# Attention with the negative row maxima as two rows of the stacked operands, in a two-layer decoder

## What was changed

The stacked operands use 48 of each 64 partitions. The change puts the maxima into the two partitions after them: in `stacked_q` these are the high and the low part of a head's negative maxima, and in `stacked_k` they are ones, which ScalarE's copy adds as a bias. The transposed scores then contract over 64 partitions, maxima included; the plain scores contract over the first 48 only. `max_split` and `maxT` shrink to 16 columns and 16 partitions. SyncE carries the maxima from `maxT` to `stacked_q` with one transfer per unit (2 partitions of 256 elements, 2 KB), eight per batch, and TensorE waits for all eight ahead of the batch's first transposed scores. `pick_head` and its matmul are gone.

```diff
--- before.py
+++ after.py
@@ -33,6 +33,7 @@
 LAG = 12
 PROBS = 6
 BLOCKS = HEADS // 2
+STACK = 3 * HD
 
 
 class Signal:
@@ -108,12 +109,12 @@
         q_high, q_low, k_high, k_low = (sba(n, [P, KT, TOK], F32R) for n in ("q_high", "q_low", "k_high", "k_low"))
         stack_q = sba("stack_q", [P, 2, 4, P], F32R)
         stack_k = sba("stack_k", [P, 2, 4, P], F32R)
-        pick_head = sba("pick_head", [P, BATCH_UNITS, P], F32R)
+        ones_rows = sba("ones_rows", [P, 1])
         V1 = sba("V1", [P, TILES, HEADS, 32])
         prob = sba("prob", [P, PROBS, 2, SEQ])
         neg_max = sba("neg_max", [P, 2, HEADS])
-        max_split = sba("max_split", [P, 2, P], F32R)
-        maxT = sba("maxT", [P, 2, SEQ], F32R)
+        max_split = sba("max_split", [P, 2, BATCH_UNITS, 2], F32R)
+        maxT = sba("maxT", [2 * BATCH_UNITS, 2, SEQ], F32R)
         outT = sba("outT", [P, 4, SEQ])
         inv_sum = sba("inv_sum", [P, 2, 2, HEADS])
 
@@ -143,7 +144,7 @@
         def attention_signals():
             return {k: signal(f"att_{k}", n) for k, n in
                     (("input", 1), ("V1", 1), ("high", KT), ("low", KT), ("stacked", 2 * BLOCKS), ("q", BLOCKS), ("k", BLOCKS),
-                     ("scores", UNITS), ("max", UNITS), ("maxsplit", BATCHES), ("maxturned", BATCHES), ("maxT", BATCHES),
+                     ("scores", UNITS), ("max", UNITS), ("maxsplit", BATCHES), ("maxturned", BATCHES), ("maxT", BATCHES), ("maxrow", 16 * UNITS),
                      ("scoresT", UNITS), ("exp", UNITS), ("pv", QUADS), ("outT", 2), ("outturned", 2), ("normed", 2),
                      ("oturned", 2), ("oT", 2))}
 
@@ -176,8 +177,8 @@
                     pe.matmul(PS[:, h % 2, :], identity16[:, :], mask[:, :, :], start=True, stop=False)
                 for qt in range(2):
                     last = pe.matmul(PS[:, h % 2, qt * SEQ:(qt + 1) * SEQ],
-                                     stacked_q[r:r + 64, g, s * SEQ + qt * P:s * SEQ + (qt + 1) * P],
-                                     stacked_k[r:r + 64, g, s * SEQ:(s + 1) * SEQ], start=(mask is None),
+                                     stacked_q[r:r + STACK, g, s * SEQ + qt * P:s * SEQ + (qt + 1) * P],
+                                     stacked_k[r:r + STACK, g, s * SEQ:(s + 1) * SEQ], start=(mask is None),
                                      stop=(mask is None or qt == 1))
                 last.then_inc(a["scores"].sem, 1)
 
@@ -185,17 +186,16 @@
 
                 s, h = n // HEADS, n % HEADS
                 g, r = h // 2, 64 * (h % 2)
-                bank, slot = 2 + h % 2, n // BATCH_UNITS % 2
+                bank = 2 + h % 2
                 if n >= 2:
                     pe.wait_ge(*a["exp"](it, n - 1))
                 if mask is not None:
                     pe.matmul(PS[:, bank, :], identity16[:, :], mask[:, :, :], start=True, stop=False)
-                pe.matmul(PS[:, bank, :].rearrange("p (k q) -> p k q", k=2), pick_head[:, n % BATCH_UNITS, :],
-                          maxT[:, slot, :].unsqueeze(1).to_broadcast([P, 2, SEQ]), start=(mask is None), stop=False)
                 for kt in range(2):
                     last = pe.matmul(PS[:, bank, kt * SEQ:(kt + 1) * SEQ],
                                      stacked_k[r:r + 64, g, s * SEQ + kt * P:s * SEQ + (kt + 1) * P],
-                                     stacked_q[r:r + 64, g, s * SEQ:(s + 1) * SEQ], start=False, stop=(kt == 1))
+                                     stacked_q[r:r + 64, g, s * SEQ:(s + 1) * SEQ], start=(mask is None),
+                                     stop=(mask is None or kt == 1))
                 last.then_inc(a["scoresT"].sem, 1)
 
             def values(quad):
@@ -213,7 +213,8 @@
             def turn_max(b):
                 pe.wait_ge(*a["maxsplit"](it, b + 1))
                 for qt in range(2):
-                    last = pe.transpose(PS[:, 7, qt * P:(qt + 1) * P], max_split[:, qt, :].bitcast(F32), identity[:, :])
+                    last = pe.transpose(PS[0:2 * BATCH_UNITS, 7, qt * P:(qt + 1) * P],
+                                        max_split[:, qt, :, :].rearrange("p u w -> p (u w)").bitcast(F32), identity[:, :])
                 last.then_inc(a["maxturned"].sem, 1)
 
             def turn_out(s):
@@ -244,7 +245,7 @@
                 t = n - LAG
                 if t >= 0:
                     if t % BATCH_UNITS == 0:
-                        pe.wait_ge(*a["maxT"](it, t // BATCH_UNITS + 1))
+                        pe.wait_ge(*a["maxrow"](it, 16 * BATCH_UNITS * (t // BATCH_UNITS + 1)))
                     scores_t(t)
                     if n == UNITS + 2:
                         turn_max(BATCHES - 1)
@@ -275,7 +276,11 @@
             for n in range(2 * BLOCKS):
                 act.wait_ge(*a["stacked"](it, n + 1))
                 dst, done = ((stacked_q, "q"), (stacked_k, "k"))[n % 2]
-                act.activation(dst[:, n // 2, :], PS[:, stack_bank(n), :], ACT.Copy).then_inc(a[done].sem, 1)
+                if n % 2:
+                    act.activation(dst[:, n // 2, :], PS[:, stack_bank(n), :], ACT.Identity, bias=ones_rows[:, :])\
+                        .then_inc(a[done].sem, 1)
+                else:
+                    act.activation(dst[:, n // 2, :], PS[:, stack_bank(n), :], ACT.Copy).then_inc(a[done].sem, 1)
             for n in range(UNITS):
                 act.wait_ge(*a["scoresT"](it, n + 1))
                 if n >= PROBS:
@@ -307,9 +312,9 @@
 
             def copy_max(b):
                 dve.wait_ge(*a["maxturned"](it, b + 1))
-                if b >= 2:
-                    dve.wait_ge(*a["scoresT"](it, (b - 1) * BATCH_UNITS))
-                dve.tensor_copy(maxT[:, b % 2, :], PS[:, 7, 0:SEQ]).then_inc(a["maxT"].sem, 1)
+                if b:
+                    dve.wait_ge(*a["maxrow"](it, 16 * BATCH_UNITS * b))
+                dve.tensor_copy(maxT[:, b % 2, :], PS[0:2 * BATCH_UNITS, 7, 0:SEQ]).then_inc(a["maxT"].sem, 1)
 
             if evacuate_values is not None:
                 evacuate_values()
@@ -322,11 +327,10 @@
                 if n % BATCH_UNITS == BATCH_UNITS - 1:
 
                     dve.wait_ge(*a["max"](it, n + 1))
-                    split = max_split[:, :, :].rearrange("p q (w r) -> p q w r", w=2)
-                    twice = neg_max[:, :, h + 1 - BATCH_UNITS:h + 1].unsqueeze(2).to_broadcast([P, 2, 2, BATCH_UNITS])
-                    high = split[:, :, :, 0:BATCH_UNITS]
-                    link(dve, dve_chain, dve.tensor_copy(high, twice))
-                    dve.tensor_tensor(split[:, :, :, BATCH_UNITS:2 * BATCH_UNITS], twice, high.bitcast(F32), ALU.subtract)\
+                    raw = neg_max[:, :, h + 1 - BATCH_UNITS:h + 1]
+                    high = max_split[:, :, :, 0]
+                    link(dve, dve_chain, dve.tensor_copy(high, raw))
+                    dve.tensor_tensor(max_split[:, :, :, 1], raw, high.bitcast(F32), ALU.subtract)\
                         .then_inc(a["maxsplit"].sem, 1)
                 if n % BATCH_UNITS == 1 and b > 0:
                     copy_max(b - 1)
@@ -340,6 +344,18 @@
                     .then_inc(a["normed"].sem, 1)
                 if s == 0 and between is not None:
                     between()
+
+        def sp_max_rows(sp, it, a):
+
+            for b in range(BATCHES):
+                sp.wait_ge(*a["maxT"](it, b + 1))
+                for i in range(BATCH_UNITS):
+                    n = b * BATCH_UNITS + i
+                    s, h = n // HEADS, n % HEADS
+                    row = 64 * (h % 2) + STACK
+                    sp.dma_start(stacked_q[row:row + 2, h // 2, s * SEQ:(s + 1) * SEQ].bitcast(F32),
+                                 maxT[2 * i:2 * i + 2, b % 2, :].bitcast(F32))\
+                        .then_inc(a["maxrow"].sem, 16)
 
         def pe_turn(pe, src, bank, tiles=TILES, first=0):
 
@@ -454,7 +470,7 @@
                       (wtf1, "wtf1"), (wtf2, "wtf2"), (gate0, "gate0"), (gate0_bias, "gate0_bias"),
                       (decay_bias, "decay_bias"), (btf1, "btf1"), (btf2, "btf2"), (wo_b, "wo_b"),
                       (cosT, "cosT"), (sinT, "sinT"), (stack_stage[0], "stack_q"), (stack_stage[1], "stack_k"),
-                      (qk[:, 0:2, :], "pick_head"),
+                      (ones_rows, "ones_rows"),
                       (block_diag, "block_diag"), (identity, "identity"),
                       (after, "after"), (upto, "upto"), (mask_stage[0], "window_mask"), (mask_stage[1], "causal_mask")]
         WEIGHTS1 = 16 * len(X1_WEIGHTS)
@@ -487,7 +503,9 @@
                 sp.wait_ge(*one["x1b"](it, 1))
                 sp.wait_ge(*one["v"](it, 1))
                 sp_load1(sp, it + 1)
+                sp_max_rows(sp, it, att1)
                 sp_store1(sp, it)
+            sp_max_rows(sp, PAIRS - 1, att1)
             sp_store1(sp, PAIRS - 1)
             sp.wait_ge(*stored1(PAIRS - 1, 32))
 
@@ -685,9 +703,6 @@
             dve.memset(V1[:, :, :, HD:HD + 1], 1.0)
             for n, dst in enumerate((stack_q, stack_k)):
```

(8 more changed lines are left out.)

## The program it belongs to

```python
def xattn(q, k, v, wq, wk, wv, wo_w, wo_b):            # layer 0, window attention, h=16, dk=16
    ...
    scores = jnp.einsum('bhnqd,bhnkd->bhnqk', qb, kband) * math.sqrt(dk)
    ...
    scores = jnp.where(valid[None, None], scores, neg)  # |key - query| <= 64
    attn = jax.nn.softmax(scores, axis=-1)
    out = jnp.einsum('bhnqk,bhnkd->bhnqd', attn, vband)

def _encoder_layer(...):                               # layer 0, two of four experts for each sequence
    ...
    scores = jnp.einsum('bhqd,bhkd->bhqk', q, k) / scale
    attn = jax.nn.softmax(scores, axis=-1)
    o = jnp.einsum('bhqk,bhkd->bhqd', attn, v).transpose(0, 2, 1, 3).reshape(b, s, d)

x = _layernorm(x + L0_attn(x))          # delta-rule style mixing, stage 1
x = _layernorm(x + L0_xattn(x, ctx))    # stage 1: 16 heads of 16, window of 64
x = _layernorm(x + L0_ffn(x))           # stage 2: encoder layers as experts, 16 heads of 16
x = _layernorm(x + L1_attn(x))          # stage 3
x = _layernorm(x + L1_xattn(x, ctx))    # stage 3
x = _layernorm(x + L1_ffn(x))           # stage 4: 32 experts, 8 chosen, 2 shared
```

## Where the time went without the edit

| what | value |
|---|---|
| runs, us | 5179.66, 5221.54, 5469.95 |
| median, us | 5221.54 |
| span of the profiled execution, us (its own time is not recorded apart from the three above) | 5185.8 |
| granted TensorE clock, mean over the span | 0.888 |
| TensorE matmul busy | 4470.0 us, 86% |
| VectorE busy | 2521.2 us, 49% |
| ScalarE busy | 1600.9 us, 31% |
| GpSimd busy | 642.7 us, 12% |
| DMA queue of SyncE, share of 16 engines | 12.5% |

### Profiler output for the unedited kernel

One profiled execution on the slowest core, in us unless ns is written; L12 is line 12 of the kernel. 1 busy time (PEld: TensorE's weight loads), 2 busy tenths in 40 slices (PEclk: granted clock), 3 DMA queues, 4 the chain that ended last, 5 costly groups with the idle time before them and its releaser, 6 DMA issues.

```text
span 5185.8 us, 65431 instructions
## 1 busy us (share of the span) xinstructions
PE 4470.0 (86%) x23168; PEld 3287.9 (63%) x23168; DVE 2521.2 (49%) x5668; ACT 1600.9 (31%) x2811; POOL 642.7 (12%) x534
## 2 busy tenths in 40 slices
PE   6888778887899999999999997777775999999995
PEld 4555555555466666666666665555554888888885
DVE  4444544354344445544445542444444555555555
ACT  2232223323333334333333331222222333333331
POOL 0000000000000000000000000000001333333332
PEclk8999889988999999999899997666665999999998
DMA  1000000000112222111222110010112000000000
GB/s 66 9 20 12 20 20 8 20 12 8 76 71 87 81 87 99 71 71 71 87 97 98 72 71 33 25 45 29 34 36 91 10 12 12 12 12 12 12 9 33
DMA packets 98406, 227.27 MB, mean 44 GB/s; under 512 B 15402, under 2 KB 61354, under 8 KB 90162
## 3 DMA queue, kind: packets, MB, share of 16 engines
q1 hardware_dynamic: 98354, 226.57, 12.5%
HBM read 196.63 MB, written 29.92 MB: 44 GB/s over the span
## 4 chain that ended last, share of the span: by engine, by line
issue 69%; PE 22%; POOL 3%; DMA 3%; DVE 1%; SPq 1%; POOLq 0%; ACT 0%; DVEq 0%; ACTq 0%
PE PS L1688 14%; PE PS L1699 7%; DMA x<-scratch_x 3%; POOL rstd L379 1%; POOL xb L1112 1%; POOL hvar L1603 1%; POOL xb L1104 0%; POOL xb L849 0%; SPq L885 0%; DVE rr L1090 0%; DVE rr L1087 0%; SPq L484 0%; DVE xn L372 0%; DVE xn L1057 0%; DVE xn L1058 0%
## 5 line engine op out<-in xcount | busy, mean ns | idle before, releaser
L319 DVE TENSOR_REDUCE neg_max<-PS 128x2 f32<-128x512 f32 x768 | 522.6, 691 | 478.6 <-PE PS L178 472.8
L283 ACT ACTIVATE prob<-PS 128x512 f32<-128x512 f32 x768 | 459.1, 598 | 682.5 <-PE PS L196 682.5
L379 POOL TENSOR_TENSOR rstd<-var_eps,minus_half 128x2 f32<-128x2 f32 (+1 forms) x136 | 103.8, 763 | 3082.9 <-DVE var_eps L368 3082.9
L1770 DVE SCALAR_TENSOR_TENSOR acc<-PS,route,acc 128x256 f32<-128x256 f32 x1088 | 451.2, 477 | 52.6 <-PE PS L1699 47.7
L1688 PE MATMUL PS<-x_high,w_high 128*128 128x512 f32 x1088 | 427.8, 393 | 26.3 <-DVEq L1789 26.3
L1811 POOL TENSOR_TENSOR h_low<-hidden_t,h_high 128x512 fp32r<-128x512 f32 x272 | 352.2, 1295 | 736.1 <-ACT h_high L1736 736.1
L1688 PE MATMUL PS<-x_low,w_high 128*128 128x512 f32 x1088 | 427.5, 393 | 0.0
L1688 PE MATMUL PS<-x_high,w_low 128*128 128x512 f32 x1088 | 424.2, 390 | 0.0
L193 PE MATMUL PS<-maxT,pick_head 128*128 128x512 f32 x768 | 414.0, 539 | 0.0
L1761 DVE TENSOR_TENSOR hidden_t<-silu_g,PS 128x512 f32<-128x512 f32 x272 | 187.0, 688 | 435.8 <-ACT silu_g L1734 435.8
L196 PE MATMUL PS<-stacked_q,stacked_k 64*128 64x256 f32 x1536 | 397.0, 339 | 0.0
(11 more groups left out here) (315 smaller groups left out, 7757.3 us busy)
## 6 DMA issues: line engine op xcount, KB each, us to landing
w_down<-in_f_down SPq DMA_DIRECT2D x32, 1408.0 KB, 9.5
w_up<-in_f_up SPq DMA_DIRECT2D x32, 1028.0 KB, 6.7
w_qkv<-in_f_qkv SPq DMA_DIRECT2D x32, 898.0 KB, 6.0
w_out<-in_f_out SPq DMA_DIRECT2D x32, 640.0 KB, 4.8
w_expert<-in_experts SPq DMA_DIRECT2D x34, 384.0 KB, 3.0
cT<-in_ctxT SPq DMA_DIRECT2D x16, 512.0 KB, 4.8
scratch_x<-y SPq DMA_DIRECT2D x16, 512.0 KB, 2.9
xT<-in_xT SPq DMA_DIRECT2D x8, 512.0 KB, 3.9
```

What stands on the lines that cost most here:

```text
L283: act.activation(prob[:, n % PROBS, :, :].rearrange("p k q -> p (k q)"), PS[:, 2 + n % 2, :], ACT.Exp)\
L319: dve.tensor_reduce(neg_max[:, :, h], PS[:, h % 2, :].rearrange("p (q k) -> p q k", q=2), AX.X, ALU.max, negate=True).then_inc(a["max"].se ...
L1770: last = dve.scalar_tensor_tensor(out=acc[:, tile, :], in0=PS[:, 4 + 2 * (n % 2) + t // 2, (t % 2) * DIM:(t % 2 + 1) * DIM], scalar=route4 ...
```

## Forecast, written ahead of the run

The prediction took attention to be bound by TensorE where the change acts. A gain of some 230 us was given back almost whole by waits of 210 to 290 us, so no real change: 5190 us, range 5080 to 5330.

## Measured

New time over old: 1.0779, so slower.

The kernel became slower: 5619.17 us (median of 4 runs, 5592.29 to 5640.37) against 5217.09 us, a ratio of 1.0779 with a 95% interval of 1.0725 to 1.0833. The prediction said 5190 us. (The kernel before has four runs by now; one of them, 5469.95 us, and some of its later runs fell in a slower state of the chip, and all ratios are taken without those.) The profiled execution took 5592.29 us, with a span of 5590.5 us.

The account below looks back on a forecast made before the run.

Parts of the forecast that it names:

- The waits: TensorE, ahead of a batch's transposed scores: waiting for eight transfers costs 9 to 12 us per pass, 210 to 290 in all.
- The gain: Attention on TensorE: removing the pick matmul saves about 11 us per pass, perhaps 7 with a window mask, some 230 in all.
- the strongest way to the other side: Transfers land a microsecond or more later and TensorE's idle stretches lower its clock: 5340 us; chance of slower by over 2% 0.25.
- The bias and the smaller split: The bias on ScalarE's copies and the smaller split on VectorE: cost nothing on the path.

## Looking back

### Why the prediction was wrong

The prediction (5190 us, 5080 to 5330, no real change; measured 5619.17) set a gain against a loss and left out what both do to TensorE's speed.

**The waits.** It said that TensorE would stand waiting for the eight transfers of each batch, 9 to 12 us for each pass, 210 to 290 us in all. Measured: 9.8 us for each pass, 236.1 us in all. The total was right, its parts less so. The issues stood 0.62 us apart and not 0.42, and TensorE went on 1.66 us after the last issue began and not 2; so the rows stood 6.06 us after the copy and not about 5, and the first wait of a pass without a mask was 4.7 us where nearly 4 were expected. The 16 passes without a mask waited 11.4 us each, the 8 with one 6.6, and the mean falls inside the range.

**The gain.** It said that the pick matmul's removal is worth some 230 us, about 7 us in each of the eight passes with a window mask and 11 in each of the sixteen without. With the removal alone, and nothing carried instead, the kernel gained 113 us. The stage of the passes with the mask kept its clock (0.91 before, 0.90 after) and took 48 us less, 6.0 for each pass, near what was forecast. In the stage of those without, the clock fell from 0.93 to 0.83, and it took 44 us less, 2.7 for each. So this term was mis-sized where the clock fell. With the waits filled with useless matmuls, at a clock of 0.900, the kernel stood 43 us above before with about 327 us put in (an estimate: 1056 filling matmuls at 0.24 us each, their spacing in a group of 14, and 73.7 us of waits that were left); so there the removal gave about 284 us, part of it from the better clock.

**The step that failed.** The sum counted the idle stretches only as time that passes. It took TensorE's clock as it was before the change, and named its fall only as the strongest way to the other side, together with transfers that land a microsecond later, for 5340 us and a chance of 0.25. Something near both came about, the rows about 1 us later and the clock down, and the price was 402 us over before and not some 120. This is the main cause of the measured result: idle stretches of up to 4.7 us ahead of the transposed scores took the granted clock from 1.00 to 0.50, and it stayed there for nearly 30 us. Over stages 1 and 2 the clock went from 0.92 to 0.75, and the matmuls of the transposed scores took 445 instead of 339 ns. When the same late rows were waited for with TensorE kept busy, the clock was 0.94 and the kernel took 5253.47 instead of 5619.17 us. That is 43 us above the kernel before on the same chip, where the change stood 402 above: with TensorE kept busy nearly the whole loss is gone, and what is left is the near balance of waits and gain that the sum had forecast. This run alone does not split the loss, since the useless matmuls also undo the fall that the removal brings by itself. The waits are shown by themselves where the pick matmul was kept: the same waits added to the kernel before came to 183.3 us and cost 641 us, with the clock down at 0.794.

**The bias and the smaller split.** It said that they cost nothing on the path. ScalarE's copy to `stacked_k` became longer, 682 ns against 592 (192 copies, 17 us in all), and VectorE's two operations of the split a little shorter (177 and 176 ns against 181 and 192). With both in place and the pick matmul removed, the passes with the mask gained 6.0 us each, near the 7 that were forecast, so about 1 us a pass is left there that could be theirs; they were not tried alone.

**Open.** Why the clock falls in the passes without a mask when the pick matmul is removed and there are no waits for rows. In the first of them it fell while both kinds of scores ran, to a mean of 0.57 over 23 us, after an idle stretch of 0.61 us, which the kernel before has too (0.64 us) at a clock of 1.00. In most of its later passes there the kernel before falls as well, but is back at 1.00 after some 7 us (1632 to 1639 us of its span), where the kernel without the pick matmul stays down. The waits for ScalarE in the last units come only after that fall, so they don't start it. Whether it is the smaller matmul work, or how the short idle stretches lie in it, no run tells apart. Nor was it tried what a wait a microsecond shorter would have cost.

### What to carry to other kernels

An idle stretch of TensorE in the middle of dense matmul work is priced by what the clock does after it, not by its length: here 236 us of waits stood for 522 us (the change against the same kernel without transfers and waits), and 183 us cost 641 us when they were added to the kernel before. Taking a matmul out of dense work can lower the clock as well: the sixteen passes without a mask gained 44 us from it and not the 176 that were forecast. Ahead of a change that puts a DMA between two matmuls, add up the issues (eight times 0.6 us) and the landing, look for stretches of the trace where TensorE stood idle as long, and read the granted clock behind them. If such a wait can't be avoided, use the data later (18 units behind instead of 12 took 412 us off and brought the kernel back to 5207.27 us), or keep TensorE busy in it.

### What the runs showed of the hardware

An issue of a transfer of 2 partitions by 1 KB on SyncE's queue took 0.56 us (median of 768), more than the 0.35 to 0.43 us of most weight loads at the kernel's start, so the issue costs no less for a transfer that is small. The Trainium skill, page "DMA: Bandwidth & Descriptors", section "Issuing engines are not separate DMA queues", calls the time to initiate a DMA usually small beside the DMA itself; here it was not: one issue took 0.56 us of the 1.66 us from its beginning to TensorE's going on, and eight lasted 4.92 us.

Useless work made a kernel faster: 1056 matmuls of 128 x 512, all of them thrown away, took it from 5619.17 to 5253.47 us.

TensorE can lose its full clock without a long wait: with the pick matmul removed and no transfers, a stretch of 23 us ran at a mean clock of 0.57 though no idle stretch in it was longer than 0.35 us and the one just before it was 0.61 us.
